# Issuing the stores of the x1 rows from ScalarE's queue at the end of its step instead of from SyncE's

**Trace summary.** How to read it: one execution, slowest core, us unless ns; L and a number is a source line. 1 busy time by engine, 2 the same in 40 slices (tenths; PEclk the granted TensorE clock), 3 DMA queues, 4 the chain that set the end, 5 groups by cost and what they waited for, 6 DMA issues and landing times. The chain is left out here.

```text
span 2747.9 us, 65677 instructions
## 1 busy us (share of the span) xinstructions
PE 2259.6 (82%) x14671; PEld 1729.4 (63%) x14671; DVE 2337.5 (85%) x10227; ACT 1562.6 (57%) x5159; POOL 1663.3 (61%) x1642
## 2 busy tenths in 40 slices
PE   0677876787777888876999999999999789999997
PEld 0555655566555555544777777777777667777775
DVE  7488887999997899977999999899999967778786
ACT  0122222444443555543888888888888845555554
POOL 3776402655655556563666666666666567777775
PEclk9987687999998999987999999999999989999998
DMA  1266664565565555573666666666666555555553
GB/s 28 87 240 243 231 230 174 190 202 199 190 204 189 188 199 188 195 140 111 203 210 201 210 212 205 200 214 210 202 215 211 171 146 148 146 147 146 145 142 79
DMA packets 336729, 493.97 MB, mean 180 GB/s; under 512 B 52893, under 2 KB 248470, under 8 KB 336654
## 3 DMA queue, kind: packets, MB, share of 16 engines
q1 hardware_dynamic: 282062, 391.88, 44.1%
q0 software_dynamic: 54592, 101.31, 14.0%
HBM read 262.65 MB, written 235.32 MB: 181 GB/s over the span
## 5 line engine op out<-in xcount | busy, mean ns | idle before, releaser
L707 PE MATMUL bank<-ident,dx 128*128 128x128 f32 x1568 | 257.7, 303 | 147.8 <-DMA dx<-in_x 98.4
L621 POOL DMA_INDIRECT ya<-in_edge_attr,trec x216 | 208.9, 967 | 263.6 <-DMA ya_d<-ya 212.7
L1085 ACT ACTIVATE junk<-bank,neg_off 128x256 bf16<-128x256 f32 (+1 forms) x416 | 219.0, 526 | 262.5 <-PE bank L710 258.9
L621 POOL DMA_INDIRECT xs<-in_x,trec x216 | 253.9, 1175 | 183.4 <-DMA trec<-trec_d 117.8
L1038 ACT ACTIVATE dT<-bank 128x512 f32<-128x512 f32 x196 | 117.1, 597 | 361.6 <-PE bank L707 361.6
L1141 ACT ACTIVATE dx<-ds,nm,rs 128x128 f32<-128x128 f32 x784 | 312.1, 483 | 7.2 <-DVE nm L1619 2.7
L707 PEld LDWEIGHTS bank<-ident,dx 128*128 128x128 f32 x1568 | 191.6, 153 | 189.8 <-issue 121.0
L621 POOL DMA_INDIRECT xd<-in_x,x_idx x196 | 186.7, 952 | 189.1 <-DVE as L1685 147.3
L624 POOL DMA_INDIRECT x_d<-ax,last_idx x196 | 223.0, 1138 | 94.1 <-issue 77.0
L624 POOL DMA_INDIRECT trec_d<-rec,t_i x196 | 205.4, 1048 | 103.7 <-issue 65.4
L621 POOL DMA_INDIRECT ya_s<-ya_d,ya_idx x196 | 191.5, 977 | 89.3 <-issue 59.1
(11 more groups left out here) (341 smaller groups left out, 6524.8 us busy)
## 6 DMA issues: line engine op xcount, KB each, us to landing
dx<-in_x SPq DMA_DIRECT2D x98, 512.0 KB, 4.4
x_d<-dx SPq DMA_DIRECT2D x98, 512.0 KB
x_nodes<-dx SPq DMA_DIRECT2D x98, 512.0 KB
dx<-x_nodes SPq DMA_DIRECT2D x98, 512.0 KB, 4.4
out<-dx SPq DMA_DIRECT2D x98, 512.0 KB, 3.0
ya_d<-ya SPq DMA_DIRECT2D x54, 520.0 KB, 4.8
wt<-in_L_gnn_W_rel SPq DMA_DIRECT2D x216, 64.0 KB
prev_r<-prev_d SPq DMA_DIRECT2D x98, 128.0 KB
```

The lines of the kernel that those rows point to most:

```text
L621: pool.indirect_dma_start(dst, None, table, bass.IndirectOffsetOnAxis(at, 0)).then_inc(s, 16)
L707: return pe.transpose(ps, rows_, ident[0:n, 0:n])
L1085: act.activation(junk[:, t % 2, 0:width], rank_ps[t % 2][:, 0:width], ACT.Relu, bias=neg_off[:, 0:1], accum_out=rank[b.slot][:, t:t + 1]). ...
```

**Old kernel.**

- median of 3 runs (lowest, highest): 2746.12 us (2744.49, 2748.79)
- the profiled execution: its time, its span: 2749.65 us, 2747.9 us
- busy over the span: PE, VectorE, ScalarE, GpSimd: 82%, 85%, 57%, 61%
- 145 to 480 us (most of phase 0): VectorE, TensorE, ScalarE busy: 282.12, 247.92, 78.13 of 335 us
- same stretch: granted TensorE clock, DMA share: 0.78, 0.63
- 550 to 900 us (phase 1): VectorE, TensorE, ScalarE busy: 311.59, 274.93, 154.10 of 350 us
- 900 to 1400 us (phase 1 and what follows it): the same three: 438.08, 404.81, 276.09 of 500 us

**Task.**

```python
# layer 0: every node
out = x @ W_root + bias + (mean of W_rel[type] products over its incoming edges, per type)
x   = layernorm(x + relu(out))                 # "x1" in the kernel
# layer 1: every node
h = relu(concat(x[src], x[dst], edge_attr) @ msg_W1 + msg_b1)
aggregated = segment_sum(h @ msg_W2 + msg_b2, dst)
u = relu(concat(x, aggregated) @ upd_W1 + upd_b1)
x = layernorm(x + layer_norm(x + u @ upd_W2 + upd_b2) * gamma + beta)
```

**Change tried.**

`keep_nodes`, which waits for the unit's x1 rows and issues their two stores, leaves SyncE's list, where it followed the load of the next unit, and enters ScalarE's, where it is the last thing of each step and turn. The waits and the transfers are the same.

```diff
@@ SyncE
-            def keep_nodes(u):
-                if not u.within(0, NU):
-                    return
-                sp.wait_ge(d_x1, u.n + 1)
-                if isinstance(u.v, int) and u.n == NU - 1:
-                    sp.wait_ge(d_kept[u.back(1).slot], u.back(1).times(32))
-                apart(sp)
-                for table in (x1_d, x1_nodes):
-                    sp.dma_start(unit_rows(table, u), flat(dx1[u.slot])).then_inc(d_kept[u.slot], 16)
...
             def phase0(b):
                 load_nodes(b.back(-1))
-                keep_nodes(b.back(1))
...
             def phase1(i, u):
                 load_types(i.back(-1))
                 load_nodes(u.back(-1))
-                keep_nodes(u.back(1))
                 keep_products(i.back(1))
@@ ScalarE
+            def keep_nodes(u):
+                if not u.within(0, NU):
+                    return
+                act.wait_ge(d_x1, u.n + 1)
+                if isinstance(u.v, int) and u.n == NU - 1:
+                    act.wait_ge(d_kept[u.back(1).slot], u.back(1).times(32))
+                apart(act)
+                for table in (x1_d, x1_nodes):
+                    act.dma_start(unit_rows(table, u), flat(dx1[u.slot])).then_inc(d_kept[u.slot], 16)
+
             def phase0(b):
                 d_deviation(b.back(1))
                 d_copy(b.back(-1), 0)
                 d_copy(b.back(-1), 1)
+                keep_nodes(b.back(1))
...
                     rank_chunk(b, t, width, batches, chunks0)
                     if t in others:
                         others[t]()
+                keep_nodes(u.back(1))
```

**Predicted.** VectorE was taken to set the pace, waiting in each step only for ScalarE's square root. The terms 10 + 5 + 4 - 10 gave 9 us more, 2755 us; range 2733 to 2775 us.

**After the run.** Run time went up by 2.5%.

The changed kernel takes 2816.39 us (median of 3, 2814.33 to 2822.07) against 2746.12 us: the ratio is 1.0249, 95% interval 1.0213 to 1.0285, so it is slower by about 70 us.

The account below looks back on a forecast made before the run.

Parts of the forecast that it names:

- the wait for the x1 rows costs nothing on ScalarE: ScalarE's list: the wait costs 0, since VectorE's norm precedes the statistics for which the next square root waits anyway.
- a slack of 0.82 us between the square root and its reader: Phase 1: 0.82 us slack against 0.80 us of issues loses 0.05 to 0.1 us in each of 49 turns, 4 us.
- the load of x now goes ahead of the stores: Phase 0: TensorE's 39.4 us wait for x shrinks, transposes and ScalarE's copies start earlier, giving back 10 us.
- phase 0 loses 10 + 5 us to the issues: Phase 0: a dozen late square roots lose 0.80 us each, 10 us; a third of 36 steps lose 0.4 us, 5 us.
- SyncE's product stores go out earlier, which helps GpSimd: Phase 0: earlier product stores help GpSimd, but VectorE doesn't wait for GpSimd there; no time counted.

**Why the prediction was wrong.**

The change takes the two x1 stores of each unit, 512 KB each, out of SyncE's list and puts them at the end of ScalarE's step or turn. The prediction was 2755 us, 9 us more than before; measured were 2816.39 us, 70 us more. The direction was right, the size and the main cause were not.

**The main cause.** In phase 1 the stores now go out at the turn's end, together with the weight loads and 5 us ahead of the load of x, and not 4.25 us behind that load. The DMA engines were 28% busy in the stretch ahead of the load of x, and are 86% busy now. In the two turns compared, one of the kernel before and a long one after the change, SyncE's four weight issues take 4.58 instead of 3.65 us, and x reaches TensorE 5.26 instead of 3.44 us after its issue. TensorE stands, the ranks behind it and then the square root come late, and that turn takes 18.85 us instead of 14.57; of the 47 turns from 480 us on 26 take over 16 us, before 5. That the late x is the link was shown by issuing the load of x ahead of the weights in the changed kernel, with nothing else altered: it took 2731.89 us where the change took 2834.98 us on the same chip, a ratio to the kernel before of 0.9911 instead of 1.027, and VectorE's wait for the square root in phase 1 was 6.5 us instead of the change's 81.5. That the stores' moment and bytes make x late was shown by two runs that left the issues on ScalarE: with the stores issued behind ScalarE's second copy of the transposes, 2.5 us ahead of the weights in the turn looked at, the ratio was 1.0079 and TensorE's wait for x in phase 1 62.1 us, and with a sixteenth of their bytes at the turn's end 1.0059 and 53.4 us, where the traces of the change and of the kernel before, from another chip, have 85.3 and 53.0 us.

**That the wait for the x1 rows costs nothing on ScalarE.** ScalarE's waits in the trace of the changed kernel name none for those rows; this step stood.

**That in phase 1 a slack of 0.82 us between the square root and its reader stands against 0.80 us of issues, so that 4 us are lost in all.** This is the step that failed. Phase 1 took 70.9 us more. The 0.82 us were read rightly, but as the slack of the square root against a delay of ScalarE's own. They are the slack of a whole chain: weight issues, load of x, transposes, ranks, square root. Any delay in it counts, and in the turn compared the change added three: 0.92 us before x was issued, 1.82 us until TensorE had it, 2.50 us behind it. Of these last, ScalarE's issues are about 0.9 us, the idle time ahead of the square root; in the same stretch TensorE's granted clock fell to a mean of 0.63, in part of it to 0.50, the lower level of 1.2 GHz.

The Trainium skill, in "TensorE: Matmul & The Clock Gate", section "Part 1: The HAM clock gate", says that the clock goes by how busy the array has lately been and falls to half of 2.4 GHz when it has idled. The trace agrees: 1.00 in the stretches before and around the wait of 3.35 us, a mean of 0.63 in the 4.60 us behind it.

**That in phase 0 the load of x now goes ahead of the stores, so that its wait shrinks, worth 10 us.** This failed too: the wait stayed (39.4 us before, 41.5 us after). SyncE no longer waited for the x1 rows there (189.1 us from 145 to 420 us before), but it waited 221.4 us until VectorE had read the x that still stood in the buffer, so the load could hardly start sooner. What the move does to this order in phase 1 was not asked. There the load had already been ahead of the stores, and lost that place; TensorE's wait for x over the run rose from 98.4 to 132.4 us.

The Trainium skill, in "DMA: Bandwidth & Descriptors", section "Issuing engines are not separate DMA queues", says that transfers issued by different engines run on the same 16 DMA engines and interleave, and that issuing elsewhere saves only the issuer's time. The traces agree: with the stores in a queue of their own, x still reached TensorE 1.82 us later after its issue in the turn compared.

**That phase 0 loses 10 + 5 us to the issues and gains 10 back.** It took 6.7 us more, near the forecast 5, and that is luck. The gain of 10 us never came, and the loss is not clear of the spread: phase 0 took 313.4 us before and 320.1 after the change, but 319.1 us in a kernel in which only phase 1 was edited. With a sixteenth of the stores' bytes it took 306.1 us with the issues on ScalarE and 307.2 us with them on SyncE, so no cost of the issues on ScalarE shows there. A count was off as well: the 10 us of loss took the square root to be late already in a dozen of about 48 steps, but the stretch read, 145 to 480 us, holds 46 square roots, 36 of them with idle time ahead, which leaves ten and makes 8 us.

**That SyncE's product stores go out earlier, which helps GpSimd.** They did go out earlier, right behind the load of x, but GpSimd's wait for them in phase 1 rose from 206.5 to 316.0 us, in longer turns. An edit that in effect only moved the product store ahead of the x1 stores took 1.0031 times the time before: a small cost, not a help.

What stays open is how the last part splits. With a sixteenth of the stores' bytes the kernel took 2775.54 us when ScalarE issued them at the turn's end and 2749.06 us when SyncE did, at the place of the kernel before; how much of these 26.5 us is ScalarE's issues and how much the earlier product store was not separated. Nor was the load of x issued first in the kernel before. That kernel waited 98.4 us for x too, and of the 103 us which that order gained on the changed kernel, 76.9 are the change's loss on that chip and 26.2 a gain beyond the kernel before.

**What to carry to other kernels.**

Moving a transfer to another engine's list moves its moment, and the moment decides which loads it meets: before such a move, look in the timeline for the loads that will be in flight then, and for who waits for them. A slack read at one instruction belongs to the whole chain that ends there, so every delay that the change puts anywhere in that chain counts against it. Where a load sits behind other issues in its list and ends a chain, as x did here, issue it first: that one line was worth 103 us on the changed kernel.

**What the runs showed of the hardware that had not been expected.**

SyncE's issuing was slower when the DMA engines were busy with stores: four weight issues took 3.65 us before (DMA engines 28% busy), 4.58 us with 1 MB of stores in flight (86%), and 3.61 us when ScalarE issued at the same moment but with a sixteenth of the bytes. So it is the bytes and not the second issuer that stretched them.

A late load didn't lengthen each turn alike. Turns went 14.7, 18.9, 14.5 us: SyncE's list ran on while VectorE waited, and issued the next x 1.18 us before VectorE's reciprocal, where in the long turn it was 3.45 us after it. A milder form of this alternation, up to 16.4 and 14.7 us in turn, also shows with the order of the kernel before and a sixteenth of the stores' bytes, so it isn't the change's alone.
